# An earlier place for four transposes in the first attention, bias operations of GpSimd in parts, and a root ahead of a move

### What does this kernel compute?

```python
x = x + _L0_xattn_ref(_layernorm(x), ctx_1024, ctx_1024, ...)   # the first attention
x = x + _L0_attn_ref(_layernorm(x), L0_attn_context, ...)       # 8 heads of 128, adds L0_attn_bout
x = x + _L0_ffn_ref(_layernorm(x), ...)
x = x + _L1_xattn_ref(_layernorm(x), ctx_1024, ctx_1024, ...)   # one shared key and value head
x = x + _L1_attn_ref(_layernorm(x), ...)                        # bias: slopes * distance
x = x + _L1_ffn_ref(_layernorm(x), ...)                         # attention and 8 experts

def _L0_xattn_ref(q, k, v, ...):                                # the loop that the change touches
    qh, kh, vh = q @ wq + bq, k @ wk + bk, v @ wv + bv          # split into 16 heads each
    attn = jnp.einsum('bhqd,bhkd->bhqk', qh, kh) / SCALE
    out = jnp.einsum('bhqk,bhkd->bhqd', jax.nn.softmax(attn, axis=-1), vh)
    return out @ wo + bo
```

### What was edited?

The turn of a batch is no longer done at the end of the batch before, but in the batch's own step 4, behind the last unit of values, which has one tile instead of two; the first block no longer has a turn. The store of the shared values and the numbering of the slots follow it. At the first joint, ScalarE computes the second root in front of the move of the first half's transposes. On GpSimd, the addition of a bias to x in the second attention is done in eight parts, each waiting for a further four exponentials, and the bias of distances is made in four parts.

```diff
--- before.py
+++ after.py
@@ -249,8 +249,8 @@
 
...
-    assert len(early) in (0, 4)
     rounds = 1 if again is None else 2
+    assert len(early) == 0 or len(early) == 4 and rounds == 1
     last_rows = dst if again is None else again
     per_half = TILES // HALVES
     slots = 4 // unit_banks
@@ -444,11 +444,13 @@
                 if early:
                     for j in range(CHUNKS):
                         move_early(j)
+                    root(0, 1)
                 move_turned(0)
                 if early:
                     move_early(CHUNKS)
-                for i in range(rounds):
-                    root(i, 1)
+                else:
+                    for i in range(rounds):
+                        root(i, 1)
                 act.wait_ge(tasks_loaded, 16 * task_loads)
                 run_moves(0, turn_after)
                 if early:
@@ -611,9 +613,11 @@
 
 
 
-    first_units = [("keys", i) for i in range(K_UNITS)] + [("shared", 0), ("values", 0), ("values", 1), ("turn", 0)]
+
+    first_units = [("keys", i) for i in range(K_UNITS)] + [("shared", 0), ("values", 0), ("values", 1)]
     odd_slots = [(0, ("values", i)) for i in range(2, V_UNITS)] + [(1, ("shared", 0)), (1, ("values", 0)), (1, ("values", 1))]
-    slots = [slot for i in range(K_UNITS) for slot in ((1, ("keys", i)), odd_slots[i])] + [(1, ("turn", 0))]
+    TURN_STEP = odd_slots.index((0, ("values", V_UNITS - 1)))
+    slots = [slot for i in range(K_UNITS) for slot in [(1, ("keys", i)), odd_slots[i]] + ([(0, ("turn", 0))] if i == TURN_STEP else [])]
     U, FIRST_UNITS = len(slots), len(first_units)
     assert U == 2 * PAIRS + 1
 
@@ -879,7 +883,7 @@
                             pe.wait_ge(shared_loaded, 32)
                         if what == "values":
                             pe.wait_ge(values_loaded, 16)
-                        project(pe, 0, first_units[u], banks[:, u % 4], max(u - 3, 0) if what != "turn" else u)
+                        project(pe, 0, first_units[u], banks[:, u % 4], max(u - 3, 0))
 
                     pe.wait_ge(keys_loaded, 32)
                     pe.wait_ge(bank_ready, 1)
@@ -1036,19 +1040,19 @@
                         if n == GROUP_PAIRS - 1 and ctx_left:
                             sp.wait_ge(projection_done, order_of(b, ("values", V_UNITS - 1)) + 1)
                             load_ctx(sp, b + 2, parity)
+                    store_values(sp, b, parity)
                     store_shared(sp, b + 1)
                     if q_left:
                         load_q(sp, b + 2, parity)
-                    store_values(sp, b + 1, 1 - parity)
 
                 store_shared(sp, 0)
                 sp.wait_ge(keys_split, K_UNITS)
                 for n in range(GROUP_PAIRS, PAIRS):
                     stack_keys(sp, n)
                 load_q(sp, 1, 1)
-                store_values(sp, 0, 0)
                 for b in range(BATCH - 1):
                     batch(b, b % 2, b < BATCH - 2, b < BATCH - 2)
+                store_values(sp, BATCH - 1, (BATCH - 1) % 2)
                 sp.wait_ge(shared_stored, 2 * CHUNKS_PER_GROUP * 16 * BATCH)
                 for i in range(2):
                     sp.wait_ge(values_stored[i], 8 * BATCH)
@@ -1124,7 +1128,7 @@
                         if n == 0:
                             pe.wait_ge(q_loaded[parity], 64 * (b - parity) + 128)
                         score(b, parity, n, 0)
-                        fill(b, 2 * n, last)
+                        fill(b, 2 * n + (n > TURN_STEP), last)
                         if n == 1 and not first:
                             weigh(b - 1, 1 - parity, 1)
                         if n == GROUP_PAIRS + 1:
@@ -1134,13 +1138,13 @@
                         elif not first:
                             turn(b - 1, PAIRS - 1, 0)
                         score(b, parity, n, 1)
-                        fill(b, 2 * n + 1, last)
+                        fill(b, 2 * n + 1 + (n > TURN_STEP), last)
                         if n > 0:
                             turn(b, n - 1, 1)
                         elif not first:
                             turn(b - 1, PAIRS - 1, 1)
-                        if n == PAIRS - 1:
-                            fill(b, U - 1, last)
+                        if n == TURN_STEP:
+                            fill(b, 2 * n + 2, last)
 
                 pe.wait_ge(bank_zeroed, 1)
                 pe.wait_ge(fold_ready, 1)
@@ -1197,15 +1201,15 @@
                 def batch(b, parity, first, last):
                     for n in range(PAIRS):
                         maximum(b, n, 0)
-                        move_slot(b, 2 * n, last)
+                        move_slot(b, 2 * n + (n > TURN_STEP), last)
                         maximum(b, n, 1)
                         if n == 1 and not first:
                             keep_heads(b - 1, 1)
                         if n == GROUP_PAIRS + 1:
                             keep_heads(b, 0)
-                        move_slot(b, 2 * n + 1, last)
-                        if n == PAIRS - 1:
-                            move_slot(b, U - 1, last)
+                        move_slot(b, 2 * n + 1 + (n > TURN_STEP), last)
+                        if n == TURN_STEP:
+                            move_slot(b, 2 * n + 2, last)
                         if n == GROUP_PAIRS:
                             invert_sums(b, 0)
                         if n == 0 and not first:
@@ -1390,7 +1394,9 @@
             @block.gpsimd
             def _(pool):
                 pool.wait_ge(out_loaded, 32)
-                nc.gpsimd.tensor_tensor(x[:], x[:], bout[:].unsqueeze(1).to_broadcast([P, TILES, DIM]), ALU.add)
+                for t in range(TILES):
+                    pool.wait_ge(exp_done, QUERY_TILES * (t + 1))
+                    nc.gpsimd.tensor_tensor(x[:, t, :], x[:, t, :], bout[:], ALU.add)
 
             @block.tensor
             def _(pe):
@@ -2422,8 +2428,11 @@
         keys_copied = [stack.enter_context(nc.semaphore(f"alibi_keys_copied{i}")) for i in range(HALVES)]
 
         def make_bias(pool):
-            nc.gpsimd.tensor_tensor(bias[:], distance[:].unsqueeze(1).to_broadcast([P, HEADS, SEQ]),
-                                    slopes[:].unsqueeze(2).to_broadcast([P, HEADS, SEQ]), ALU.mult)
+            quarter = HEADS // 4
+            for i in range(4):
+                part = slice(i * quarter, (i + 1) * quarter)
+                nc.gpsimd.tensor_tensor(bias[:, part], distance[:].unsqueeze(1).to_broadcast([P, quarter, SEQ]),
+                                        slopes[:, part].unsqueeze(2).to_broadcast([P, quarter, SEQ]), ALU.mult)
 
         tasks = []
         for half in range(HALVES):
```

### What did one profiled run look like?

How to read it: one execution, slowest core, us unless ns; L and a number is a source line. 1 busy time by engine, 2 the same in 40 slices (tenths; PEclk the granted TensorE clock), 3 DMA queues, 4 the chain that set the end, 5 groups by cost and what they waited for, 6 DMA issues and landing times. The chain is left out here.

```text
span 2353.3 us, 39851 instructions
## 1 busy us (share of the span) xinstructions
PE 2169.7 (92%) x15922; PEld 1494.4 (64%) x15922; DVE 1315.9 (56%) x2293; ACT 1000.7 (43%) x1874; POOL 331.6 (14%) x366
## 2 busy tenths in 40 slices
PE   7999999999999987999998899978999999887796
PEld 4777777777777765555554677855555554545695
DVE  4555555556556554555553344347777773666554
ACT  2555555555555552333433011114666664515121
POOL 3322232222222200000000000013000000000241
PEclk9999999999999998999999899998999999898798
DMA  8777776777667731000000222123112111113312
GB/s 244 166 164 175 171 180 158 167 172 167 159 159 173 176 67 51 6 12 6 6 1 5 111 75 87 54 49 75 33 28 36 30 19 34 34 28 136 134 48 78
DMA packets 102282, 216.18 MB, mean 92 GB/s; under 512 B 58786, under 2 KB 67371, under 8 KB 96500
## 3 DMA queue, kind: packets, MB, share of 16 engines
q1 hardware_dynamic: 98788, 204.80, 35.0%
q0 software_dynamic: 2208, 6.03, 0.8%
q10 hardware_dynamic: 1104, 2.82, 0.5%
HBM read 91.16 MB, written 15.20 MB: 45 GB/s over the span
## 5 line engine op out<-in xcount | busy, mean ns | idle before, releaser
L1160 DVE TENSOR_REDUCE L_xattn_maxima<-L_xattn_scores 128x1 f32<-128x1024 f32 (+1 forms) x256 | 253.7, 991 | 247.0 <-PE L_xattn_scores L1080 245.9
L1230 ACT ACTIVATE L_xattn_probs_t<-L_xattn_turned 128x1024 f32<-128x1024 f32 (+1 forms) x256 | 220.9, 863 | 350.5 <-PE L_xattn_turned L1092 350.5
L2091 DVE TENSOR_REDUCE shared_half_maxima<-shared_ring 128x1 f32<-128x578 f32 (+1 forms) x251 | 244.3, 990 | 90.0 <-PE shared_ring L1997 86.8
L2171 ACT ACTIVATE shared_exps<-shared_scores 128x512 f32<-128x512 f32 (+1 forms) x416 | 225.7, 594 | 122.5 <-PE shared_scores L2018 121.8
L1242 ACT ACTIVATE L_xattn_probs<-L_xattn_scores,L_xattn_maxima 128x1024 f32<-128x1024 f32 (+1 forms) x256 | 235.6, 925 | 36.8 <-DVE L_xattn_maxima L1163 36.8
L1092 PEld LDWEIGHTS L_xattn_turned<-ident,L_xattn_probs 128*128 128x128 f32 x1664 | 195.2, 143 | 77.1 <-issue 44.8
L1092 PE MATMUL L_xattn_turned<-ident,L_xattn_probs 128*128 128x128 f32 x1664 | 231.0, 278 | 10.1 <-ACT L_xattn_probs_t L1230 7.8
L739 PE MATMUL L_xattn_projected<-L_xattn_wv,L_xattn_ctx 128*128 128x256 f32 x816 | 203.6, 391 | 0.0
L733 PE MATMUL L_xattn_projected<-L_xattn_ctx,L_xattn_wk 128*128 128x400 f32 x480 | 182.3, 502 | 2.5 <-DVE L_xattn_v_shared L787 0.8
L1080 PE MATMUL L_xattn_scores<-L_xattn_k_stack,L_xattn_q_stack 128*128 128x512 f32 (+1 forms) x512 | 157.9, 390 | 24.3 <-ACT L_xattn_probs L1242 14.9
L739 PEld LDWEIGHTS L_xattn_projected<-L_xattn_wv,L_xattn_ctx 128*128 128x128 f32 x816 | 144.2, 187 | 22.4
(11 more groups left out here) (399 smaller groups left out, 3138.3 us busy)
## 6 DMA issues: line engine op xcount, KB each, us to landing
L_xattn_k_stack<-L_xattn_k_part SPq DMA_DIRECT2D x504, 200.2 KB, 4.2
L_xattn_ctx<-in_ctx_t SPq DMA_DIRECT2D x15, 1602.0 KB, 8.2
ffn_task<-in_ffn_task SPq DMA_DIRECT2D x16, 1024.0 KB, 6.9
experts_w_in<-in_expert_in SPq DMA_DIRECT2D x8, 1024.0 KB, 11.5
shared_k<-k_scratch SPq DMA_DIRECT2D x64, 100.1 KB, 3.3
k_scratch<-L_xattn_shared_part SPq DMA_DIRECT2D x128, 32.0 KB, 1.7
shared_q<-q_scratch SPq DMA_DIRECT2D x64, 64.0 KB, 3.5
experts_w_out<-in_expert_out SPq DMA_DIRECT2D x8, 512.0 KB, 13.5
```

Of the source, the lines that this page charges most:

```text
L1160: nc.vector.reduce_max(maxima[n % 2][:, half:half + 1], cols, axis=AX).then_inc(halves_maxed, 1)
L1230: nc.scalar.activation(probs_t[:, t:t + m, p * P:(p + 1) * P], turned_tiles[:, 0:m, :], ACT.Copy).then_inc(turned_moved, 1)
L2091: nc.vector.reduce_max(half_maxima[:, n, half:half + 1], found[:, 0:HALF_STARTS[half + 1] - HALF_STARTS[half]], axis=AX).then_inc(ring_max ...
L2171: nc.scalar.activation(exps[n % 2][0:m, h * BANK:(h + 1) * BANK], scores[0:m, h, :], ACT.Exp, scale=SCALE).then_inc(exps_done, 1)
```

### What were the times without the change?

| | |
|---|---|
| three runs | 2345.95, 2354.06, 2355.29 us |
| profiled execution, its own time | 2355.2 us |
| its span | 2353.3 us, granted TensorE clock 0.959 of full speed on average |
| TensorE (PE) | busy 2169.7 us, 92% of the span |
| VectorE (DVE) | busy 1315.9 us, 56% |
| ScalarE (ACT) | busy 1000.7 us, 43% |
| GpSimd (POOL) | busy 331.6 us, 14% |
| idle of TensorE before the scores of the first attention (L1080) | 24.3 us, of which 14.9 waiting for ScalarE (L1242) |

### Did it help?

The edit saved 0.95% of the run time.

The kernel after took 2327.95 us (median of five, 2326.63 to 2335.00), the kernel before 2353.19 us in the same comparison (2345.95 to 2355.29): a ratio of 0.9905, with a 95% interval of 0.9883 to 0.9927. By this ratio it is some 22 us faster (25 by the two medians). Its profiled execution took 2331.49 us.

What follows compares the result with a forecast made beforehand. It took TensorE, hardly ever idle in the first attention's loop, as the bound: 0.60 + 0.31 - 0.25 = 0.66 us a batch, times 15, 9.9 us, plus perhaps one each from first block and root; 2343 us, range 2337 to 2351.

Steps and rivals of the forecast that it cites:

- the first mechanism: First attention's loop: the shared values' four transposes, 0.66 us, leave step 7 and fit TensorE's 0.76 us idle gap in step 4.
- one border too many: First attention's loop: the gain of 0.66 us a batch was counted for 15 batches that had the transposes at their end.
- the transposes gone from step 7: Step 7 of the first attention's loop: without the four transposes it takes 5.61 instead of 6.21 us, 0.60 us back.
- the bank wait gone from step 0: Step 0: the key projection no longer waits for VectorE to empty the one projection bank, 0.31 us back.
- the estimate that VectorE's copies out of the one projection bank would delay the next key projection by 0.25 us: Step 4: copies end 0.25 us after the key projection would start and delay the next maximum; a cost of 0.25 us.
- The divided GpSimd operations: GpSimd's divided operations do the same work beside a busy TensorE; given no gain.
- The way to a slower kernel that the forecast named: Second attention: eight bias additions or their waits hold VectorE up; about 2366 us. Chance of over 0.5% slower: 0.03.
- the root: At the joint: one more microsecond may come from the root.
- The transposes that the first block loses: First block: one more microsecond may come from losing its transposes.

### Why was the forecast too small?

The direction and the first mechanism were right; two gains were missing, one cost was counted that is not there, and one border too many. The kernel became 22 us faster (0.9905, 0.9883 to 0.9927) and not 10.

- The main cause is the place of the four transposes of the shared values. With the moved turn alone the kernel was 18 us faster (ratio 0.9924, 0.9905 to 0.9943). TensorE idled for 0.76 us in step 4 of each batch until ScalarE's exponentials let the next scores begin, and the transposes, 0.60 us, went into that gap; 0.32 us of it were left, as part of them overlaps with the work in front. A batch fell from 52.42 to 51.44 us. This holds for 14 of the 15 borders between batches: at the one to the last batch the two steps together took 10.70 us before and after, as TensorE waits for ScalarE there. So the steps gave 13.7 us. In step 2, which has no gap, the same transposes left a batch at 52.34 us, so it is the gap and not the border that counts.
- I gave the loop 9.9 us: 0.60 for the transposes gone from step 7, 0.31 for the bank wait gone from step 0, less 0.25, times 15. The step that failed is the estimate that VectorE's copies out of the one projection bank would delay the next key projection by 0.25 us. They end 0.40 us before it, as the transposes began 0.92 us before the score that ends the gap; steps 4 and 5 did not grow. The bank wait in step 0 was sized at 0.31 us and gave back 0.39, the transposes in step 7 at 0.60 and gave 0.59. That is 0.98 instead of 0.66 us a batch. I multiplied by 15 borders where 14 gave something, so the loop's steps gave 13.7 us, 3.8 more than forecast.
- Not in the sum at all: in 6 of 32 weighing steps, 104 short matmuls in a row, TensorE stopped with nothing named that it waited for, within the row or right behind it. This made the steps up to 1.9 us longer, 8.5 to 8.8 us in all; with the moved turn alone and in the kernel after it was 3.2 and 3.6. With 16, 32 or 64 idle transposes once in front of the loop, other steps stopped, for 4.2, 4.5 and 5.9 us; with one of the moved transposes instead of four, it was 7.0. So these 5 us depend on instructions that do nothing for the loop, and are luck of the change and not its merit. That TensorE waits for the next block of instructions is argued, not shown: each stop of the kernel before ended 2.5 to 2.9 us behind the start of a packet of the instruction queue, but such packets also lie in most of the steps without a stop.
- The forecast gave the divided GpSimd operations nothing, and this failed for one of the two. I read GpSimd as working beside a busy TensorE, and left VectorE out, whose multiplication could not run beside the 4.51 us of the undivided addition: 4.85 instead of 0.75 us, with TensorE idle for 3.12 us. With this division alone the kernel was 3.3 us faster (0.9986, 0.9976 to 0.9997). In the first two traces it looks like 5.2 us, since the granted clock fell behind the idle time, as in three of six such traces. The way to a slower kernel that the forecast named, that the eight waiting parts hold VectorE up, exists but is harmless: they cost it 0.4 us each, and moved behind the multiplications, where they held up nothing, they left the second attention at 365.00 us against 365.05.
- The bias of distances in four parts and the root at the joint gave nothing that can be measured alone (0.9992 and 0.9998). Of the root I had expected one microsecond: the transposes behind it wait for another move of ScalarE, and they began 6.01 us behind the variance in five of the six traces with the root ahead, against 5.51 to 5.83 in seven of the ten without. The joint's 1.6 us between the two first traces are the clock's: its last four matmuls took 3.61 us before, in a spell of half clock, and 1.96 after.
- The transposes that the first block loses gave nothing that stands out: the first score came at 40.21 to 41.58 us in seven traces with them, and at 39.59 to 41.69 in six without.

The four ratios of the parts alone multiply to 0.9900, and the whole measured 0.9905, well within the intervals: the parts add up. In microseconds, 13.7 from the gap, some 5 from the stops that moved, and 3.3 from the divided addition make the 22.

### What carries over to other kernels?

In a loop bound by TensorE, look for the step in which it waits for another engine's chain, and put the work there that has no place of its own; what it costs is then what exceeds the gap, 0 for four transposes and 0.22 us for eight. When GpSimd runs beside VectorE, ask which single instruction of either is long, not how much work there is: the same addition in eight instructions let VectorE in. And before a gain of some microseconds is put down to a change in a long unrolled program, compare steps that the change does not touch: here they gave about 5 of 22 us.

### What did the runs show of the hardware?

- GpSimd's 4.51 us operation on SBUF kept VectorE's 0.75 us multiplication from SBUF to SBUF out until its end (4.85 us), while a reciprocal of one column went through in 0.16 us and a reduction that reads PSUM beside such an operation took its usual 1.22.
- TensorE can stop for up to 2 us inside a row of 104 short matmuls with nothing named. The places are nearly the same in each trace of one program, and 32 more instructions in front of the loop moved them.
- A TensorE idle for about 3 us was followed by half clock in three traces (3.12 and 3.27 us idle by 6.8 us of it, 2.55 us idle by 3.4) and by none in three others (2.61, 2.61 and 3.24 us idle). The last one is of the same kernel as the first, so what such a gap costs differs between executions.
